# An expert layer on one core: one rstd for three batches, one check fewer, shorter routing, and gate and up weights taken from DRAM

### What is the reference?

```python
def _L0_ffn_ref(hidden_states, gate_w, w1, w2, w3):
    x = hidden_states.reshape(-1, Hv)              # 2048 tokens, 128 channels
    scores = x @ gate_w.T                          # 8 experts
    mult1, mult2, idx = _sparse_mixer_top2(scores, JITTER_EPS)
    out = jnp.zeros_like(x)
    for e in range(E):
        w_tok = mult1 * (idx[:, 0] == e) + mult2 * (idx[:, 1] == e)
        h = jax.nn.silu(x @ w1[e].T) * (x @ w3[e].T)      # 128 -> 512
        out = out + w_tok[:, None] * (h @ w2[e].T)        # 512 -> 128
    return out.reshape(Bv, Sv, Hv)
...
x = x + 0.5 * _L0_ffn_ref(_layernorm(x), gate_w, w1, w2, w3)
x = x + _L0_attn_ref(_layernorm(x), W_qkv, W_proj, b_proj)
x = x + 0.5 * _L0_ffn_ref(_layernorm(x), gate_w, w1, w2, w3)
```

### Which lines change?

The prologue takes the statistics of batches 5, 6 and 7 in one stretch of VectorE's program (those of batch 5 in two halves), and GpSimd computes one rstd for the three. Layer f = 0 checks after 2, 3 and 5 batches, no longer after 4. The routing drops the clipped copy `gap0`: the tanh reads `gap` itself, with the clipping moved behind it, and may start right after `gap` is there. The count of rows is kept only once from the second batch on. TensorE's and ScalarE's order in the prologue is adapted. The weights' copy in SBUF, `w13_all` (4 MB, loaded in the prologue), is gone; each tile takes its 512 KB in two transfers from the inputs in DRAM, where it took them in one from SBUF.

```diff
-CHECKS = tuple(tuple((m, full_after(m)) for m in ms) for ms in ((2, 3, 4, 5), (2, 3, 4, 5, 6, 7)))
+CHECKS = tuple(tuple((m, full_after(m)) for m in ms) for ms in ((2, 3, 5), (2, 3, 4, 5, 6, 7)))
...
-        w13_all = sb("w13_all", [P, E, 2, F])
...
-            for i, weights in enumerate((w1, w3)):
-                sp.dma_start(w13_all[:, :, i, :], weights).then_inc(w13_all_loaded, 16)
...
-                if f == 0 and c == 0:
-                    sp.wait_ge(w13_all_loaded, 32)
-                sp.dma_start(w13[f][:, w:w + 1, :, :], w13_all[:, bass.ds((rows_at[f, c] >> REG_BITS).with_bounds(min_val=0, max_val=E - 1), 1), :, :])\
-                    .then_inc(w13_loaded[f][w], 16)
+                expert = (rows_at[f, c] >> REG_BITS).with_bounds(min_val=0, max_val=E - 1)
+                for i, weights in enumerate((w1, w3)):
+                    sp.dma_start(w13[f][:, w:w + 1, i, :], weights[:, bass.ds(expert, 1), :])\
+                        .then_inc(w13_loaded[f][w], 16)
...
-            load_rstd(5)
             for b in range(NB - WOVEN):
                 for j in range(TPB):
                     scatter(0, b, j)
-                if b < 2:
-                    load_rstd(6 + b)
+                if b == 0:
+                    pool.wait_ge(var_ready, NL)
+                    rstd_of(slice(TL * 5, NT), var_eps, rstd, rstd_ready)
...
-                    nc.scalar.activation(tanh[:, 0:n], gap0[:, 0:n], ACT.Tanh, scale=0.5).then_inc(tanh_ready, 1)
+                    nc.scalar.activation(tanh[:, 0:n], gap[:, 0:n], ACT.Tanh, scale=-0.5).then_inc(tanh_ready, 1)
...
-                v.tensor_tensor(gap[:, 0:n], S[:, rows].unsqueeze(2).broadcast_to([P, n, K, E]), best, ALU.subtract)
+                if group > 1:
+                    dve.wait_ge(tanh_ready, group - 1)
+                v.tensor_tensor(gap[:, 0:n], S[:, rows].unsqueeze(2).broadcast_to([P, n, K, E]), best, ALU.subtract)\
+                    .then_inc(gap_ready, 1)
...
-                v.tensor_scalar(gap0[:, 0:n], gap[:, 0:n], 0.0, None, ALU.min).then_inc(gap_ready, 1)
...
-                v.tensor_scalar(less[:, 0:n], tanh[:, 0:n], -1.0, 1.0, ALU.mult, ALU.add).then_inc(dve_own, 1)
+                v.tensor_scalar(less[:, 0:n], tanh[:, 0:n], 1.0, 1.0, ALU.add, ALU.max).then_inc(dve_own, 1)
...
-            load_stats(5)
+            dve.wait_ge(x_loaded[5], 16)
+            half_stats(span(5), stats)
             route_top(0, 0)
...
             slot_rows(0, 0)
-            load_shift(5)
+            rest_stats(span(5), stats, mv, var_eps, var_ready)
+            load_stats(6)
+            load_stats(7)
             route_top(1, 0)
             route_choose(1, 0)
-            load_stats(6)
...
             slot_rows(1, 0)
+            load_shift(5)
             route_top(2, 0)
...
-            load_shift(6)
             route_count(2, 0)
-            load_stats(7)
...
-            weave(step, ((lambda: early(4), 6), (lambda: early(5), 6), (lambda: ranks(last_b, 0), 12),
+            weave(step, ((lambda: early_ranks(0, 5), 6), (lambda: early_lists(0, 5), 6), (lambda: ranks(last_b, 0), 12),
```

More of the change, by code:

```diff
@@ L26 @@
 NL = NB
+LOADS = 6
 TL = NT // NL
@@ L140, in build @@
         region = sb("region", [P, E], I32)
-        minus_half = sb("minus_half", [P, TL])
+        minus_half = sb("minus_half", [P, NT - TL * (LOADS - 1)])
         pad_rows = sb("pad_rows", [P, E + SPARE, ROW])
@@ L170, in build @@
         gap = sb("gap", [P, TG, K, E])
-        gap0 = sb("gap0", [P, TG, K, E])
         factor = sb("factor", [P, TG, K, E])
@@ L181, in build @@
         chosen_sum = sb("chosen_sum", [P, TG // TPB, E])
-        carry = sb("carry", [P, NB + 1, E], BF16)
+        carry = sb("carry", [P, M0, E], BF16)
         carry_wide = sb("carry_wide", [P, NM, P], BF16)
@@ L254, in build @@
         w2_loaded = sem("w2_loaded")
-        w13_all_loaded = sem("w13_all_loaded")
         w13_loaded = [[sem(f"w13_loaded{f}_{i}") for i in range(WR)] for f in range(2)]
@@ L365, in alone, with count_of @@
                     tile(c)
+        def count_of(m):
+            if m < M0:
+                return carry[:, m, :]
+            return carry_wide[:, m - M0, :].rearrange("p (e j) -> p e j", e=E)[:, :, 0]
         def scattered_upto(engine, f, n):
@@ L601, in xn @@
             def xn(b, tiles=range(TPB)):
-                act.wait_ge(shift_ready, b // BL + 1)
+                act.wait_ge(shift_ready, min(b, LOADS - 1) + 1)
                 for t in (TPB * b + j for j in tiles):
@@ L636, in _ @@
             xnT_copy(1, 0)
-            xn(2)
-            scores_copy(1, 0)
-            xnT_copy(2, 0)
             routing_tanh(0, 0)
-            for b in range(3, NB):
+            for b in range(2, NB):
                 xn(b)
-                if b > 5:
-                    routing_tanh((2, 4)[b - 6], 0)
-                scores_copy(b - 1, 0)
+                if b == 6:
+                    routing_tanh(2, 0)
+                if b != 5:
+                    scores_copy(b - 1, 0)
                 xnT_copy(b, 0)
                 if b == 4:
+                    scores_copy(4, 0)
                     routing_tanh(1, 0)
             scores_copy(NB - 1, 0)
+            routing_tanh(4, 0)
             def x_copy(f, c):
@@ L725, in _ @@
             v = nc.vector
+            reached = {}
             def span(b):
@@ L730, in stats_of, with half_stats @@
             def stats_of(s, st, m, ve, ready):
+                half_stats(s, st)
+                rest_stats(s, st, m, ve, ready)
+            def half_stats(s, st):
                 for t in range(s.start, s.stop):
@@ L733, in stats_of, with rest_stats @@
                 last.then_inc(dve_own, 1)
-                dve.wait_ge(dve_own, own.next())
+                reached["stats", s.start] = own.next()
+            def rest_stats(s, st, m, ve, ready):
+                dve.wait_ge(dve_own, reached["stats", s.start])
                 for t in range(s.start, s.stop):
@@ L746, in shift_of @@
                 v.scalar_tensor_tensor(sh[:, s], m[:, s, 0], -1.0, r[:, s], ALU.mult, ALU.mult).then_inc(ready, 1)
-            reached = {}
             def route_top(b, f=1):
@@ L775, in route_choose @@
                 dve.wait_ge(dve_own, reached["top"])
-                if group > 1:
-                    dve.wait_ge(tanh_ready, group - 1)
-                v.tensor_scalar(gap0[:, 0:n], gap[:, 0:n], 0.0, None, ALU.min).then_inc(gap_ready, 1)
                 v.tensor_tensor(onehot[:, 0:n], top_at[:, 0:n, 0:K].unsqueeze(3).broadcast_to([P, n, K, E]),
@@ L805, in route_count @@
                     if m >= M0:
[L806 to L810, removed]
+                        last = v.tensor_tensor(carry_wide[:, m - M0, :].rearrange("p (e j) -> p e j", e=E),
+                                               count_of(m - 1).unsqueeze(2).broadcast_to([P, E, TPE]),
+                                               chosen_sum[:, i, :].unsqueeze(2).broadcast_to([P, E, TPE]), ALU.add)
+                    else:
+                        last = v.tensor_tensor(carry[:, m, :], carry[:, m - 1, :], chosen_sum[:, i, :], ALU.add)
+                    last.then_inc(carry_ready, 1)
                     if i < n // TPB - 1:
@@ L1004, in xn_rows @@
             def xn_rows(b):
-                dve.wait_ge(rstd_ready, NL + b + 1)
+                dve.wait_ge(rstd_ready, LOADS + b + 1)
                 for t in range(TPB * b, TPB * (b + 1)):
@@ L1063, in load_shift @@
                 dve.wait_ge(rstd_ready, n + 1)
-                shift_of(slice(TL * n, TL * (n + 1)), mv, rstd, shift, shift_ready)
+                shift_of(slice(TL * n, TL * (n + 1) if n < LOADS - 1 else NT), mv, rstd, shift, shift_ready)
             load_stats(0)
@@ L1101, in _ @@
             early_tables(0, 3)
-            load_shift(7)
             route_count(4, 0)
@@ L1107, in _ @@
             slot_rows(4, 0)
-            def early(m):
-                early_places(0, m)
-                early_tables(0, m)
             last_b = NB - 1
-            rest = ((lambda: early(4), 6), (lambda: early(5), 6), (lambda: route_top(last_b, 0), 7),
+            rest = ((lambda: early_places(0, 5), 6), (lambda: early_tables(0, 5), 6), (lambda: route_top(last_b, 0), 7),
                     (lambda: route_choose(last_b, 0), 9), (lambda: route_count(last_b, 0), 11),
@@ L1180, in ranks @@
                        chosen[:, j:j + 1, :].broadcast_to([P, n - 1 - j, E]), start=False, stop=False)
-                mm(rank_ps[:, 0:n, :], ones_b[:], carry[:, first:first + 1, :].broadcast_to([P, n, E]),
+                mm(rank_ps[:, 0:n, :], ones_b[:], count_of(first).unsqueeze(1).broadcast_to([P, n, E]),
                    start=False, stop=True).then_inc(rank_ready, 1)
@@ L1195, in rows_of @@
                 if m == NB:
-                    mm(count_ps, ones_b[:], carry[:, NB, :], start=True, stop=True).then_inc(count_ready, 1)
+                    mm(count_ps, ones_b[:], count_of(NB), start=True, stop=True).then_inc(count_ready, 1)
```

(23 more changed lines are left out.)

### Where does the old version spend its time?

One profiled execution on the slowest core, in us unless ns is written; L12 is line 12 of the kernel. 1 busy time (PEld: TensorE's weight loads), 2 busy tenths in 40 slices (PEclk: granted clock), 3 DMA queues, 4 the chain that ended last, 5 costly groups with the idle time before them and its releaser, 6 DMA issues.

```text
span 318.5 us, 7768 instructions
## 1 busy us (share of the span) xinstructions
PE 271.0 (85%) x2279; PEld 257.5 (81%) x2279; DVE 166.8 (52%) x776; ACT 123.5 (39%) x325; POOL 160.9 (51%) x200
## 2 busy tenths in 40 slices
PE   0754699999999999999585879989999999999920
PEld 0633599999999999999584678989999999999910
DVE  7887266422222365879968395848661222222442
ACT  3642333344444444453232324334434444444400
POOL 5578724777333352534775727273775323333320
PEclk9999979999999999999999799999999999999975
DMA  5995996785777676534235544435679666667643
GB/s 152 370 417 203 309 266 237 248 281 183 271 267 246 216 275 220 190 111 166 60 116 191 153 164 145 166 122 196 220 244 307 237 232 231 229 244 248 200 127 115
DMA packets 43449, 68.28 MB, mean 214 GB/s; under 512 B 5616, under 2 KB 29552, under 8 KB 43280
## 3 DMA queue, kind: packets, MB, share of 16 engines
q1 hardware_dynamic: 36688, 57.58, 52.8%
q0 software_dynamic: 4416, 9.12, 8.6%
q10 hardware_dynamic: 2304, 1.07, 1.2%
HBM read 16.79 MB, written 12.15 MB: 91 GB/s over the span
## 4 chain that ended last, share of the span: by engine, by line
PE 66%; DVE 14%; DMA 7%; issue 5%; POOL 3%; SPq 1%; ACT 1%; ACTq 1%; DVEq 0%; POOLq 0%
PE bank L1278 37%; PE bank L1288 17%; PE bank L1260 2%; PE bank L1329 2%; DMA Y<-results 2%; DMA xg<-sorted_rows 2%; POOL sorted_rows L505 2%; DMA sorted_rows<-xrow,slot 2%; DVE hT L948 2%; DVE stats L732 1%; PE bank L1344 1%; POOL rstd L498 1%; PE bank L1337 1%; DMA X<-x_in 1%; DVE Y L952 1%
## 5 line engine op out<-in xcount | busy, mean ns | idle before, releaser
L1278 PE MATMUL bank<-xT,w 128*128 128x128 f32 x1184 | 150.0, 281 | 1.4 <-ACT xT L599 0.7
L1278 PEld LDWEIGHTS bank<-xT,w 128*128 128x128 f32 x1184 | 141.6, 196 | 3.5 <-ACT xT L599 1.7
L512 POOL DMA_INDIRECT results<-y,xg x74 | 72.3, 977 | 79.6 <-ACT y L662 71.5
L948 DVE TENSOR_TENSOR hT<-bank,silu 128x512 f32<-128x512 f32 x74 | 51.0, 689 | 91.9 <-PE bank L1278 91.9
L1288 PE MATMUL bank<-w_sb,hT 128*128 x592 | 79.0, 277 | 0.8 <-ACT y L662 0.6
L505 POOL DMA_INDIRECT sorted_rows<-xrow,slot x64 | 62.1, 970 | 24.3 <-issue 17.9
L1288 PEld LDWEIGHTS bank<-w_sb,hT 128*128 128x128 f32 x592 | 72.3, 193 | 1.7 <-issue 1.2
L599 ACT ACTIVATE silu<-bank 128x512 f32<-128x512 f32 x74 | 44.2, 597 | 39.9 <-PE bank L1278 39.3
L662 ACT ACTIVATE y<-bank,xg 128x128 f32<-128x128 f32 x74 | 27.1, 367 | 40.8 <-PE bank L1288 37.5
L498 POOL TENSOR_TENSOR rstd<-var_eps,minus_half 128x2 f32<-128x2 f32 x24 | 17.2, 716 | 39.1 <-DVE var_eps L739 39.1
L599 ACT ACTIVATE xT<-bank 128x128 f32<-128x128 f32 x74 | 20.6, 278 | 40.3 <-PE bank L1260 39.0
(11 more groups left out here) (134 smaller groups left out, 248.3 us busy)
## 6 DMA issues: line engine op xcount, KB each, us to landing
w<-w_all SPq DMA_DIRECT2D x74, 512.0 KB, 3.3
xg<-sorted_rows SPq DMA_DIRECT2D x74, 65.0 KB, 2.8
w_all<-w_in SPq DMA_DIRECT2D x2, 2048.0 KB, 13.8
Y<-results SPq DMA_DIRECT2D x16, 256.0 KB, 3.3
w_sb<-w_in SPq DMA_DIRECT2D x1, 2048.0 KB, 21.1
results<-y,xg POOLq DMA_INDIRECT x74, 2.7
sorted_rows<-pad_rows ACTq DMA_DIRECT2D x16, 65.0 KB
X<-x_in SPq DMA_DIRECT2D x8, 128.0 KB, 3.2
```

Of the source, the lines that this page charges most:

```text
L512: g.indirect_dma_start(out=results[f], out_offset=bass.IndirectOffsetOnAxis(ap=xg[f][:, s, C:C + 1].bitcast(I32), axis=0), in_=y[f][:, s, ...
L948: v.tensor_tensor(hT[:, c % PR, :], up_ps[:], silu[:, c % PR, :], ALU.mult).then_inc(hT_ready[f], 1)
L1278: last = mm(ps[:, cols], w13[f][:, c % WR, i, cols], xT[:, c % PR, :], start=True, stop=True)
```

### How long did it take before?

| | before |
|---|---|
| median of three runs | 320.83 us |
| profiled execution, its own time / its span in the trace | 320.28 us / 318.5 us |
| TensorE matmul busy | 271.0 us, 85% of the span |
| VectorE busy / GpSimd busy / ScalarE busy | 166.8 / 160.9 / 123.5 us |
| bytes moved by the DMA engines | 68.28 MB, 214 GB/s |
| read from HBM | 16.79 MB |

### Did it help?

Slower: a run takes 0.7% more time than it did.

The changed kernel took 323.17 us, the median of 20 runs (319.96 to 325.46), beside 320.75 us for the kernel before: a ratio of 1.007, 95% interval 1.005 to 1.009. It became slower by 2.4 us. All ratios and intervals are of the runs in the faster of two states alone, so that a ratio can differ a little from the quotient of the medians beside it. The profiled execution took 323.38 us, with a span of 321.6 us.

A forecast was written before the change was run, and what follows sets the result against it. The prediction took TensorE as the limit in the tiles, with gains only where it waits at the start: 2.0 us plus 1.4 us is 3.4 us, less about half a microsecond leaves 2.9 us, so 317.9 us, range 314.0 to 321.5 us.

The forecast's parts named there:

- The 4 MB gone let the scatters land 2.0 us sooner, so the first tile starts 2.0 us sooner.: At the start: without the SBUF copy, the second batch's last scatter lands in the median time, not 5.32 us; 2.0 us less.
- The statistics of three batches and the shorter routing cancel, and count as nothing.: In the prologue: shorter routing issues the scatter tenths of a microsecond earlier, three batches of statistics take that back; counted nothing.
- the scatter that the prediction looked at: The second batch's last scatter, awaited by the first tile: from 5.32 us to land to the median of 3.3 us.
- One check fewer gives 1.4 us, with half a microsecond taken off for the scatters of the third batch.: Behind the first tile: one of two checks falls away, 1.4 us less; about half a microsecond off for third-batch scatters.
- the two rows that the prediction subtracted: Profile rows for the two checks' ranks on TensorE behind the first tile, starting at 36.55 and 37.93 us, 1.38 us apart.
- For the tiles nothing, since a little more time for weights isn't waited for.: In the tiles: weights, asked for about three tiles ahead, may take a little longer from DRAM without being waited for; nothing counted.
- The way to the other side, 0.1 us per tile.: In all 74 tiles: rows or weights come late, 0.1 us each, adding 7.4 us, 325.3 us; slower by over 0.3%: chance 0.12.

### Why was the prediction wrong?

The main cause of the loss is the meeting of the change's two parts: weights that come from DRAM, and a new prologue that makes a check late. With the weights' part alone the kernel took 319.98 us beside 320.34 us (ratio 0.9984), with the prologue's part alone 319.37 us (0.9972), with both 323.17 us beside 320.75 us (1.007), and 1.0073 when measured again.

The traces show the meeting in SyncE's queue at the start of the first layer. In the kernel before SyncE waited for the rows of tile 0 until 29.50 us and asked for the weights of tiles 1 to 3 at 30.74 us, in three transfers from SBUF; tile 1 started behind two checks at 39.10 us. With the weights' part alone tile 0's rows were there sooner, these weights were asked for at 27.57 us, and of their six transfers from DRAM those for tile 2 had landed at 34.09 us, before the rows of tile 1 were asked for (tile 1 at 38.71 us). The new prologue finishes the check after three batches, which names the experts of tiles 1 to 4, 2.9 us later (29.73 instead of 26.81 us). With both parts the six transfers therefore start only at 30.68 us, the rows of tile 1 stand behind them and land at 40.54 us, and tile 1 starts at 40.59 us. GpSimd carries this on: it sends the result of tile 0 at 46.63 us (45.16 before), and its last scatter follows 24.8 us later in its program, at 71.47 us (69.92 before). The rows of tiles 13 and 14 wait for that scatter, and from tile 15 to tile 35 the changed kernel is 2.1 to 2.4 us behind in both its profiles, which is about the measured loss.

Three moves of a few lines each, with the rest of both parts left in, came out nearer to the kernel before: asking for the rows of tile 1 ahead of the weights of tiles 2 and 3 (ratio 0.9997), the check ahead of the last batch's scores on TensorE (1.0021), and, from tile 14 on, rows ahead of weights (1.001). The first and third lie with their intervals below that of the changed kernel, which itself was not measured on their chip. On a chip where it was, the first and third move together took 321.4 us beside 322.76 us for the changed kernel and 320.67 us for the kernel before.

Point by point:

- **The 4 MB gone let the scatters land 2.0 us sooner, so the first tile starts 2.0 us sooner.** The first half held: the second batch's last scatter had taken 5.32 us, and now the rows of tile 0 could be asked for at 27.01 us, where it had been 29.50 us. The second half failed. TensorE took tile 0 at 32.19 us (31.92 before), with its last product of the prologue started at 30.94 us and no wait for rows behind it. The wait for the rows was the last one to end before, but the prologue ended hardly sooner than that wait: with the weights' part alone the rows were asked for at 26.40 us, and tile 0 came only 0.33 us sooner, at 31.59 us.
- **The statistics of three batches and the shorter routing cancel, and count as nothing.** For the scatter that the prediction looked at this held: the second batch's last one was issued at 23.97 us before and after. As a term for the whole prologue it failed, and it is the step that turned the sign. With TensorE's new order the check after three batches came 2.9 us later, and the routing of the last group of the prologue ended at 32.88 us, not 30.70. With the check's part on TensorE put back ahead of the last batch alone, its table was there 1.8 us sooner (27.93 us). The prediction didn't look at the table that lets SyncE ask for weights.
- **One check fewer gives 1.4 us, with half a microsecond taken off for the scatters of the third batch.** The size was about right: the two rows that the prediction subtracted are of different instructions, and from L1212 to L1212 it is 1.54 us; with its rows asked for sooner tile 1 started 5.60 us after tile 0, where it had been 7.18. But in the changed kernel tile 1 waited for its rows until 40.54 us, so that nothing came of it. With the weights in SBUF they land at 38.51 us, and 0.5 us of the 1.4 remains (tile 1 at 38.56 us, 39.10 before).
- **For the tiles nothing, since a little more time for weights isn't waited for.** Right from 240 to 300 us, where TensorE stays busy throughout. Wrong at the start: the weights themselves aren't waited for, but the rows behind them are, at tile 1 for 5.68 and 5.29 us after their issue in the two profiles, and at tile 14 for 4.45 us in one of them.
- **The way to the other side, 0.1 us per tile.** Its mechanism was near the truth, its place was not: in the two profiles of the changed kernel the loss at tile 14 is 2.2 and 1.7 us, from a few waits in the first 14 tiles, and none comes from waits spread over all 74.

The Trainium skill, in "DMA: Bandwidth & Descriptors", section "Queues, rings and completion order", says that on each DMA engine descriptors are consumed in ring order. The rows of tile 1 fit this without showing it: they land 5.68, 5.29 and 3.76 us after their issue behind six transfers (three profiles with the same program up to there), and 4.3 us behind two.

What stays open is how much of the loss hangs on the rows of tile 1 alone. With a tile's weights in one transfer of 4 KB pieces tile 1 started at 40.06 us, as late as in one profile of the changed kernel, and yet the ratio was 1.0022. With the rows of tile 1 asked for sooner tile 1 started at 37.80 us, 2.8 us sooner; of that lead 1.7 us were left at tile 5, which waited for a scatter that landed at 50.1 us, and nothing at tile 13 (77.45 us, 77.51 in the changed kernel). The step from tile 13 to tile 14 took 4.82 us in one profile of the changed kernel and 3.13 us in the other. And the gains of the moves don't add: with rows ahead of weights at both places the ratio is 1.0022.

### What carries over to other kernels?

When a change has two parts, measure each alone and both: here each is slightly faster or even, and together they lose 0.7%. A step that takes load off one stretch may pile it up in the next one, so look for which table or semaphore lets the next transfers start, and what small, awaited transfer stands behind them in the same queue. Where both go through one queue, ask first for what is awaited first, ahead of bulk data that is wanted later. And follow a late start through the order of every engine: here a late first result showed again 24.8 us later on GpSimd, as a late last scatter.

### What did the runs show of the hardware?

Moving one tile's 512 KB of weights costs more DMA time from DRAM than from SBUF, and the length of the pieces hardly matters. Times of single pieces, from six profiles:

```text
source, piece                       median ns  mean ns  DMA engine-us per tile (sum)
SBUF, 4 KB (before)                    164       179      22.9
SBUF, 4 KB (prologue's part alone)     164       179      22.9
DRAM, 2 KB (weights' part alone)        84       105      26.8
DRAM, 2 KB (changed)                    84       108      27.6
DRAM, 2 KB (changed, once more)         84       109      27.9
DRAM, 4 KB (one transfer)              159       222      28.4
```

The median per byte is alike. What DRAM adds is in the tail: 17 to 24% more in the sum per tile, and in the kernel with 4 KB pieces one in ten took over 398 ns, where from SBUF it was 234 ns. The queue that carries them shows it on the page too (packets, MB, share of 16 engines), before the change:

```profile
q1 hardware_dynamic: 36688, 57.58, 52.8%
```

and after it, with 4 MB less to move:

```profile
q1 hardware_dynamic: 45264, 53.39, 55.9%
```

The Trainium skill, in "DMA: Bandwidth & Descriptors", section "Why small descriptors are slow (HBM only)", tells of a cost per piece that transfers within SBUF don't have; between 2 and 4 KB the traces here show none.
